# Two chained per-sample channel maps: the last pair stored in blocks of rows, 16 of its channels computed a second time

**Profiler page.** One profiled execution on the slowest core, in us unless ns is written; L12 is line 12 of the kernel. 1 busy time (PEld: TensorE's weight loads), 2 busy tenths in 40 slices (PEclk: granted clock), 3 DMA queues, 4 the chain that ended last, 5 costly groups with the idle time before them and its releaser, 6 DMA issues.

```text
span 640.3 us, 5935 instructions
## 1 busy us (share of the span) xinstructions
PE 538.1 (84%) x2308; PEld 234.1 (37%) x2308; DVE 329.2 (51%) x259; ACT 323.1 (50%) x321; POOL 124.0 (19%) x263
## 2 busy tenths in 40 slices
PE   1899999999889888898898888988988988889870
PEld 0344444444334333333343333333433433334330
DVE  0266666666455455545554555455445544554460
ACT  0466666666455455544554555455445545554450
POOL 2222222222122121221221211212212112122000
PEclk9999999999999999999999999999999999999995
DMA  9999999999999999999999999999999999999996
GB/s 362 434 404 430 431 429 430 432 428 432 434 427 432 433 428 432 433 428 432 432 430 430 433 431 430 430 432 430 431 432 430 429 433 430 430 433 430 429 431 272
DMA packets 18930, 271.81 MB, mean 425 GB/s; under 512 B 2241, under 2 KB 2274, under 8 KB 2274
## 3 DMA queue, kind: packets, MB, share of 16 engines
q1 hardware_dynamic: 9504, 137.37, 50.4%
q10 hardware_dynamic: 9410, 134.26, 49.0%
HBM read 137.40 MB, written 134.22 MB: 424 GB/s over the span
## 4 chain that ended last, share of the span: by engine, by line
DMA 65%; PE 29%; DVE 3%; POOLq 0%; ACT 0%; issue 0%; DVEq 0%; POOL 0%; SPq 0%; ACTq 0%
DMA out_dram<-xt 38%; DMA xt<-in_x_dram 25%; PE acc L160 25%; PE acc L155 4%; DMA w_sb<-in_w_dram 1%; DVE xt L228 1%; DVE xt L230 1%; DVEq L39 0%; ACT L249 0%; POOLq L127 0%; POOLq L130 0%; POOL map0T L137 0%; ACT both L249 0%; POOL map L138 0%; SPq L105 0%
## 5 line engine op out<-in xcount | busy, mean ns | idle before, releaser
L160 PE MATMUL acc<-xt,both 64*128 64x512 f32 x2048 | 472.2, 603 | 69.4 <-DMA xt<-in_x_dram 67.3
L253 ACT ACTIVATE xt<-acc,bias_of 64x1024 f32<-64x1024 f32 x256 | 283.6, 1108 | 282.4 <-PE acc L160 280.1
L228 DVE TENSOR_SCALAR xt<-acc,bias_of 64x1024 f32<-64x1024 f32 x128 | 163.3, 1276 | 279.1 <-PE acc L160 279.1
L160 PEld LDWEIGHTS acc<-xt,both 64*128 64x128 f32 x2048 | 189.6, 187 | 320.7 <-issue 210.8
L230 DVE TENSOR_SCALAR xt<-acc,bias_of 64x1024 f32<-64x1024 f32 x128 | 165.0, 1289 | 1.9
L137 POOL TENSOR_TENSOR map0T<-w0T_sb,ident 128x128 f32<-128x128 f32 x128 | 65.5, 512 | 467.0 <-PE acc L155 455.3
L155 PE MATMUL acc<-map,map0T 128*128 128x256 f32 x256 | 73.3, 409 | 1.0 <-POOL map L138 1.0
L138 POOL TENSOR_TENSOR map<-w_sb,ident 128x128 f32<-128x128 f32 x128 | 65.4, 511 | 0.0
L155 PEld LDWEIGHTS acc<-map,map0T 128*128 128x128 f32 x256 | 43.8, 191 | 52.4 <-issue 36.4
L249 ACT ACTIVATE both<-acc 128x512 f32<-128x512 f32 x64 | 38.2, 597 | 0.7
L249 ACT ACT_TABLE_LOAD x1 | 1.3, 1283 | 17.4 <-PE acc L155 17.4
(11 more groups left out here) (3 smaller groups left out, 0.3 us busy)
## 6 DMA issues: line engine op xcount, KB each, us to landing
xt<-in_x_dram SPq DMA_DIRECT2D x64, 2048.0 KB, 27.0
out_dram<-xt ACTq DMA_DIRECT2D x64, 2048.0 KB, 40.4
w_sb<-in_w_dram SPq DMA_DIRECT2D x1, 2048.0 KB, 9.4
w0T_sb<-in_w0T_dram SPq DMA_DIRECT2D x1, 1024.0 KB, 4.8
cond_sb<-in_conds_dram ACTq DMA_DIRECT2D x1, 1.0 KB
bias_sb<-in_bias_dram ACTq DMA_DIRECT2D x1, 16.0 KB, 9.4
cond_rep<-in_conds_dram ACTq DMA_DIRECT2D x1, 16.0 KB, 11.0
```

The costliest lines, as they stand in the source:

```text
L160: return nc.tensor.matmul(acc[:, j * CHUNK:(j + 1) * CHUNK], both[k * HC:(k + 1) * HC, buf, u, k, :], xt[k * HC:(k + 1) * HC, slot, u * T ...
L228: nc.vector.tensor_scalar(xt[0:HC, q % SLOTS, a:a + HALF], acc0[0:HC, a:a + HALF], bias_of[0:HC, 2 * q:2 * q + 1], None, ALU.add)
L253: return nc.scalar.activation(xt[HC:C, q % SLOTS, v * T + a:v * T + a + HALF], acc1[v * HC:(v + 1) * HC, a:a + HALF], ACT.Identity, bias=b ...
```

**Old kernel.**

| | before |
|---|---|
| time, median of 3 | 642.19 us (642.09 to 642.31) |
| profiled execution: its time, span | 642.1 us, 640.3 us |
| TensorE busy | 538.1 us (84%) |
| VectorE, ScalarE, GpSimd busy | 329.2, 323.1, 124.0 us |
| moved | 271.81 MB, mean 425 GB/s |
| chain that ended last | DMA 65%, PE 29%, DVE 3% |
| stores | 64 of 2048 KB, 40.4 us from issue to landing (median) |
| loads | 64 of 2048 KB, 27.0 us (median) |

**Computes.**

```python
def reference(x, itok_B_0_15, itok_B_0_31, L0_cond_weights, L1_cond_weights, L1_cond_biases):
    ...
        W = weights[condition]
        return jnp.einsum('bct,bcd->bdt', x, W)
    ...
        w = weights[subjects]
        b = biases[subjects]
        out = jnp.einsum('bct,bcd->bdt', x, w)
        return out + jnp.transpose(b, (0, 2, 1))
    x = x + _L0_cond_ref(x, L0_cond_weights, itok_B_0_15)
    x = x + _L1_cond_ref(x, itok_B_0_31, L1_cond_weights, L1_cond_biases)
    return x
```

**Modification.** The last pair is computed in another order of channels: its map's columns and its bias are permuted, so that partition 64k + 32h + 4e + r of a new tile `last` holds what row 64k + 16r + 8h + e of the pair's output needs. It is stored by six transfers in place of one: ScalarE issues, for each h, e from 0 to 3 of sample 0 (16 rows); GpSimd issues e from 5 to 7 of sample 0 (12 rows) and all of sample 1 (32 rows), and ahead of each such two a small copy of five partitions into `aside`, which nothing reads. The eight rows with e = 4 of sample 0, 16 channels, are not stored from `last`. TensorE computes these channels again after the pair, with a map of 16 columns, into the banks of acc0 and acc1 that the first halves have left; VectorE and ScalarE evict them to `spare` by 1024 columns each, and ScalarE issues two stores of them. `last_rows` and `away_rows` are the views of the output that these use. The last store's semaphores are waited for one by one.

```diff
--- before.py
+++ after.py
@@ -35,6 +35,11 @@
     x_pairs = x.rearrange("(q k) (i u) t -> q (k i) (u t)", k=2, u=2)
     out_pairs = out.rearrange("(q k) (i u) t -> q (k i) (u t)", k=2, u=2)
 
+
+    AWAY = 4
+    last_rows = out_pairs[PAIRS - 1, :, :].rearrange("(k r h e) f -> k h e r f", k=2, r=4, h=2)
+    away_rows = out[B - 2, :, :].rearrange("(m e u) t -> e m u t", e=8, u=2)[AWAY, :, :, :]
+
     ctx = ExitStack()
     with ctx:
         def sb(name, shape, dt=fp32):
@@ -55,12 +60,20 @@
         bias_sb = sb("bias_sb", [C, S1])
         biasT = sb("biasT", [S1, 2, HC])
         bias_of = sb("bias_of", [C, B])
+        biasT_last = sb("biasT_last", [S1, C])
+        biasT_away = sb("biasT_away", [S1, 16])
+        bias_last = sb("bias_last", [C, 2])
+        bias_away = sb("bias_away", [16, 2])
+        last = sb("last", [C, 2 * T])
+        spare = sb("spare", [C, T])
+        aside = sb("aside", [5, 2, 32], int32)
         ident = sb("ident", [C, C])
 
         map0T = sb("map0T", [C, 2, 2, 2, HC])
         map1 = sb("map1", [C, 2, 2, 2, HC])
 
         both = sb("both", [C, 2, 2, 2, C])
+        both_away = sb("both_away", [HC, 2, 16])
         xt = sb("xt", [C, SLOTS, 2 * T])
 
         acc0 = pb("acc0", [C, T])
@@ -93,6 +106,17 @@
         hi_out = [sem(f"hi_out{s}") for s in range(SLOTS)]
         x_loaded = [sem(f"x_loaded{q}") for q in range(SLOTS)]
         stored = [sem(f"stored{q}") for q in range(SLOTS)]
+        picked_last = sem("picked_last")
+        picked_away = sem("picked_away")
+        bias_last_ready = sem("bias_last_ready")
+        bias_away_ready = sem("bias_away_ready")
+        away_done = [sem(f"away_done{a}") for a in range(2)]
+        away_out = [sem(f"away_out{a}") for a in range(2)]
+        low_stored = [sem(f"low_stored{h}") for h in range(2)]
+        mid_stored = [sem(f"mid_stored{h}") for h in range(2)]
+        high_stored = [sem(f"high_stored{h}") for h in range(2)]
+        aside_filled = [sem(f"aside_filled{h}") for h in range(2)]
+        away_stored = [sem(f"away_stored{a}") for a in range(2)]
 
         w0T_v = w0T_sb[:, :, :].rearrange("p s (i u) -> p s u i", u=2)
         w1_v = w1_sb[:, :, :].rearrange("p s (i u) -> p s u i", u=2)
@@ -138,6 +162,17 @@
                 added = nc.gpsimd.tensor_tensor(map1[:, q % 2, k, :, :], w1_v[:, bass.ds(i1[b % GROUP], 1), :, :], ident_v, ALU.add)
                 if k == 1:
                     added.then_inc(maps_ready[q % SLOTS], 1)
+            for h in range(2):
+
+                nc.gpsimd.dma_start(aside[:, :, h * 16:(h + 1) * 16],
+                                    row[0:5, 0:64].rearrange("p (a b) -> p a b", a=2)[:, :, 0:16]).then_inc(aside_filled[h], LOAD)
+                if h == 0:
+                    pool.wait_ge(hi_out[SLOTS - 1], 2 * TURNS)
+                at = 32 * h
+                nc.gpsimd.dma_start(last_rows[0, h, AWAY + 1:8, :, :],
+                                    last[at + 4 * AWAY + 4:at + 32, :]).then_inc(mid_stored[h], LOAD)
+                nc.gpsimd.dma_start(last_rows[1, h, :, :, :],
+                                    last[HC + at:HC + at + 32, :]).then_inc(high_stored[h], LOAD)
 
         @block.tensor
         def _(pe):
@@ -148,6 +183,8 @@
             pe.wait_ge(onehot_ready, 1)
             pe.wait_ge(biasT_ready, 1)
             nc.tensor.matmul(acc1[:, 0:B], biasT[:, :, :], onehot[:, :], start=True, stop=True).then_inc(picked, 1)
+            nc.tensor.matmul(acc0[:, CHUNK:CHUNK + 2], biasT_last[:, :], onehot[:, B - 2:B], start=True, stop=True).then_inc(picked_last, 1)
+            nc.tensor.matmul(acc1[0:16, CHUNK:CHUNK + 2], biasT_away[:, :], onehot[:, B - 2:B], start=True, stop=True).then_inc(picked_away, 1)
 
             def combine(slot):
 
@@ -205,6 +242,8 @@
                     pair(s, twos, twos_before if s == 0 else twos, after if wraps else now, loads, begins and s == 0, ends and wraps)
 
             pe.wait_ge(bias_ready, 1)
+            pe.wait_ge(bias_last_ready, 1)
+            pe.wait_ge(bias_away_ready, 1)
             pe.wait_ge(maps_ready[0], 1)
             combine(0)
             group(2, 0, 2, 1, LOAD, True, False)
@@ -212,29 +251,52 @@
                 group(now * 2, now * 2 - 2, now + 1, now, now * LOAD, False, False)
             group(2 * TURNS, 2 * TURNS - 2, TURNS + 1, TURNS, TURNS * LOAD, False, True)
 
+            pe.wait_ge(lo_out[SLOTS - 1], 2 * TURNS)
+            for j in range(T // CHUNK):
+                acc, at = (acc0, acc1)[j // 2], j % 2 * CHUNK
+                for u in range(2):
+                    away = nc.tensor.matmul(acc[0:16, at:at + CHUNK], both_away[:, u, :],
+                                            xt[0:HC, SLOTS - 1, u * T + j * CHUNK:u * T + (j + 1) * CHUNK],
+                                            start=u == 0, stop=u == 1)
+                if j % 2 == 1:
+                    away.then_inc(away_done[j // 2], 1)
+
         @block.vector
         def _(dve):
             dve.wait_ge(row_ready, 1)
             dve.wait_ge(rep_loaded, LOAD)
             nc.vector.tensor_tensor(onehot[:, :], cond_rep[:, :], row[:, :], ALU.is_equal).then_inc(onehot_ready, 1)
             dve.wait_ge(turned, 1)
-            nc.vector.tensor_copy(biasT[:, :, :], acc0[0:S1, 0:C].rearrange("s (i u) -> s u i", u=2)).then_inc(biasT_ready, 1)
+            nc.vector.tensor_copy(biasT[:, :, :], acc0[0:S1, 0:C].rearrange("s (i u) -> s u i", u=2))
+            nc.vector.tensor_copy(biasT_last[:, :].rearrange("c (u s r) -> c u r s", u=2, r=4),
+                                  acc0[0:S1, 0:C].rearrange("c (r s u) -> c u r s", u=2, r=4))
+            nc.vector.tensor_copy(biasT_away[:, :].rearrange("c (m u) -> c m u", u=2),
+                                  acc0[0:S1, 0:C].rearrange("c (m e u) -> c e m u", e=8, u=2)[:, AWAY, :, :]).then_inc(biasT_ready, 1)
             dve.wait_ge(picked, 1)
             nc.vector.tensor_copy(bias_of[:, :], acc1[:, 0:B]).then_inc(bias_ready, 1)
+            dve.wait_ge(picked_last, 1)
+            nc.vector.tensor_copy(bias_last[:, :], acc0[:, CHUNK:CHUNK + 2]).then_inc(bias_last_ready, 1)
+            dve.wait_ge(picked_away, 1)
+            nc.vector.tensor_copy(bias_away[:, :], acc1[0:16, CHUNK:CHUNK + 2]).then_inc(bias_away_ready, 1)
             dve.wait_ge(bias_ready, 1)
 
-            def even_out(q, a):
-
-                nc.vector.tensor_scalar(xt[0:HC, q % SLOTS, a:a + HALF], acc0[0:HC, a:a + HALF],
-                                        bias_of[0:HC, 2 * q:2 * q + 1], None, ALU.add)
-                return nc.vector.tensor_scalar(xt[0:HC, q % SLOTS, T + a:T + a + HALF], acc0[HC:C, a:a + HALF],
-                                               bias_of[HC:C, 2 * q:2 * q + 1], None, ALU.add)
+            def even_out(to, bias, a):
+
+                nc.vector.tensor_scalar(to[0:HC, a:a + HALF], acc0[0:HC, a:a + HALF], bias[0:HC, :], None, ALU.add)
+                return nc.vector.tensor_scalar(to[0:HC, T + a:T + a + HALF], acc0[HC:C, a:a + HALF], bias[HC:C, :], None, ALU.add)
 
             for q in range(PAIRS):
+                to, bias = xt[:, q % SLOTS, :], bias_of[:, 2 * q:2 * q + 1]
+                if q == PAIRS - 1:
+                    dve.wait_ge(bias_last_ready, 1)
+                    to, bias = last[:, :], bias_last[:, 0:1]
                 dve.wait_ge(lo_done0, q + 1)
-                even_out(q, 0).then_inc(lo_out[q % SLOTS], 1)
+                even_out(to, bias, 0).then_inc(lo_out[q % SLOTS], 1)
                 dve.wait_ge(hi_done0, q + 1)
-                even_out(q, HALF).then_inc(hi_out[q % SLOTS], 1)
+                even_out(to, bias, HALF).then_inc(hi_out[q % SLOTS], 1)
+            dve.wait_ge(bias_away_ready, 1)
+            dve.wait_ge(away_done[0], 1)
+            nc.vector.tensor_scalar(spare[0:16, 0:HALF], acc0[0:16, 0:HALF], bias_away[:, 0:1], None, ALU.add).then_inc(away_out[0], 1)
 
         @block.scalar
         def _(act):
@@ -246,27 +308,60 @@
             def copy_maps(q):
 
                 act.wait_ge(combined, q + 1)
+                if q == PAIRS - 1:
+                    crossed = acc1[:, CB:T].rearrange("p (u k c) -> p u k c", u=2, k=2)
+                    for k in range(2):
+                        for u in range(2):
+                            nc.scalar.activation(
+                                both[k * HC:(k + 1) * HC, 1, u, k, :].rearrange("p (v s r) -> p v r s", v=2, r=4),
+                                crossed[k * HC:(k + 1) * HC, u, k, :].rearrange("p (v r s) -> p v r s", v=2, r=4), ACT.Identity)
+                    for u in range(2):
+                        copied = nc.scalar.activation(
+                            both_away[:, u, :].rearrange("p (m v) -> p v m", v=2),
+                            crossed[0:HC, u, 0, :].rearrange("p (v m e) -> p e v m", v=2, e=8)[:, AWAY, :, :], ACT.Identity)
+                    copied.then_inc(both_ready[q % SLOTS], 1)
+                    return
```

(40 more changed lines are left out.)

**After the run.** New time over old: 0.9951, so close to no change.

The changed kernel takes 639.15 us (median of 6 runs, 638.88 to 639.21). The kernel before took 642.23 us beside it (6 runs, 642.03 to 642.74). The ratio is 0.9951, 95% interval 0.9938 to 0.9963: faster by about 0.5%, 3.1 us. The profiled execution took 638.88 us with a span of 637.0 us, against 642.1 and 640.3 us.

A forecast was written before the change was run, and what follows sets the result against it. The prediction took data transfer to bound the kernel, most plainly at its end. Tail gained 3.9 us, less about 0.6 us for spare stores and a few tenths for issues: 3.1 us off, 639.1 us, range 638.0 to 641.3.

The forecast's parts named there:

- The main cause: End of the last store: one transfer engine still has 8 rows to do when fifteen are done; the change takes them away.
- The strongest rival: Last store: wrong engine relieved or GpSimd's blocks fall on others; tail stays, about 643.5 us; slower in all had chance 0.10.
- The size of the tail: End of the last store: single 16 KB packets on one engine from 635.2 to 639.1 us, 3.9 us.
- What is given back: End of the last store: two spare stores cost about 0.6 us, five more GpSimd issues a few tenths.
- The gain: End of the last store: the tail from 635.2 to 639.1 us goes away, 3.9 us gained.
- Off the path: After the last pair: eight extra matmuls, at most 0.9 us each, end about 629 us; eviction and issue by 631.
- A step that missed: Before the last pair: six small map copies delay pair 63 by about 1 us, inside the backlog of 6 us.
- Where the blocks land: Last store: blocks fall on engines as meant, so the 8 rows set aside come from one engine.

**Why the prediction was right, and which of its steps missed.**

**The main cause, as predicted.** The time is set by the last of the 16 transfer engines to finish its part of the last pair's store, and one engine was late. In the kernel before fifteen had ended by 635.68 us and one wrote alone until 639.36 us. The change takes that engine's eight rows of 16 KB (block 4, those with e = 4) away, and the last data ends at 635.93 us, 3.43 us earlier; the span falls by 3.3 us and the median by 3.1 us (642.23 to 639.15). Two runs pin it to that engine. With the eight rows stored from the large tile after all, and row order, two queues and second computation kept, the kernel took 642.70 us. With eight other rows (block 3, e = 3) set aside in their place it took 643.45 us, and the single rows at the end came from GpSimd's queue, which then carried the block in question. So the gain comes neither from fewer rows in the large stores nor from two issuing queues, but from these rows.

**The strongest rival** was that the engine relieved would be the wrong one, with 643.5 us. It did not happen in the change. The kernel that sets block 3 aside is that case, and it took 643.45 us.

**The size of the tail.** The prediction had 3.9 us, read from single packets in slices of 0.41 us. It is 3.68 us between the fifteenth engine and the last. It also said that nearly the whole part of the last store (8 rows) was left to that engine when fifteen were done. Six rows were: 3.68 us at 0.61 us each. The others end one after another from 633.4 to 635.7 us.

**What is given back.** 0.6 us for the spare stores and a few tenths for GpSimd's issues had been counted, 0.8 us in all. In the two profiled executions it is 0.25 us: the last data ends at 635.93 us, where the fifteenth engine had ended at 635.68 us. So this term was put too high by 0.55 us. Without the spare stores the kernel took 638.56 us, 0.6 us less than with them, with intervals that overlap, and its last data ended 0.3 us earlier. The gain was put too high by 0.2 us and what is given back by 0.55 us, so the last data came 3.43 us earlier where 3.1 us had been summed up. Of that the span shows 3.3 us and the medians 3.1 us. That the forecast of 639.1 us meets 639.15 us so closely is in part luck: its terms are off by 0.2 and 0.55 us, and the 0.3 us that the last data gained beyond the forecast do not show in the medians.

**Off the path.** The eight extra matmuls were put at most 0.9 us each, to end about 629 us: they took 7.04 us together, 0.88 each, and ended at 627.9 us. Eviction and issue were over by 630.4 us (forecast 631). All of it lay under transfers that ran to 635.9 us.

**A step that missed.** The six small copies of the last map were said to delay the last pair by about 1 us, inside the backlog. Before, and then in the changed kernel (start us, us, engine, line, operation):

```profile
609.04 3.70 PE L160 MATMUL acc<-xt,both 64*128 64x512 f32 x16
609.24 0.60 ACT L249 ACTIVATE both<-acc 128x512 f32<-128x512 f32 x1
...
608.68 4.03 PE L197 MATMUL acc<-xt,both 64*128 64x512 f32 x16
608.89 1.26 ACT L315 ACTIVATE both<-acc 64x128 f32<-64x128 f32 x4
610.16 0.25 ACT L319 ACTIVATE both_away<-acc 64x16 f32<-64x16 f32 x2
```

The copies do take ScalarE 1.51 us (1.26 and 0.25) in place of 0.60 us for the one copy, but TensorE lost only 0.33 us by it in the pair before (16 instructions of terms in 4.03 us, before 3.70 us), and then still waited 1.08 us for the last load, before 1.43 us. So the last pair was not delayed at all: the wait for a load shrank by what the copies cost.

**Where the blocks land.** That each block of four rows falls on one engine, and the same one for both queues, had been taken as meant. The Trainium skill (DMA: Bandwidth & Descriptors, Why a DMA increments its semaphore by 16 and not by 1) says that a transfer is shared by k engines, the largest k up to 16 that divides the slowest dimension of both its sides; ScalarE's goes to the lowest k engines, and GpSimd's, where k is under 16, to k consecutive ones from a cursor. The runs agree with it as far as they reach: by that rule block 4 lies on the same engine whether ScalarE sends it (last row at 639.57 us) or GpSimd does (last data at 640.05 us), and each time the tail is back. The trace does not number the engines, but the late one can be told by its long rows, shown below: of GpSimd's 96 rows in the kernel that sends block 4 on its queue four are long (0.615 to 0.625 us), and of its 88 in the changed kernel, which leaves block 4 out, none is, all took 0.611 us.

**What makes it late.** It is not the loads of TensorE's instructions, 16 KB each, which also run on the transfer engines: with TensorE's loop written out there were 18 of them in place of 7, and the kernel before took 642.31 us. In the kernel before its lag grows evenly. Of the sixteen semaphore writes at the end of each store, the last comes behind the fifteenth by (us, from the transfer records):

```
last write at        253   312   371   430   479   488   547   606
last after 15th      0.0   0.6   1.0   1.6   2.1   1.7   2.2   2.8
```

That is 0.09 us for each pair of 9.7 us, about 1%, with one step down where the fifteenth itself fell back by 0.5 us. Up to 253 us another engine was as far behind or further. The records also show where the time goes: this engine's rows take longer. From 190 to 290 us, where no instruction load runs, 2629 rows of 16 KB begin. All but 102 take 0.611 to 0.613 us, and these 102 take 0.614 to 0.644 us. No two of the 102 overlap by more than 0.014 us, though together they fill 63 us of the 100: they follow one another as the rows of a single engine do. They are rows of loads and of stores. What they take above 0.611 us is 0.93 us together, 0.09 us for each of these 10.3 pairs, which is the growth of the late engine's lag. At the end of the kernel it is not so: all 221 rows that begin after 626 us, its own among them, take 0.611 us.

**What stays open** is why the rows of this one engine are longer; no run here tells.

**To carry to other kernels.**

This kernel, bound by transfers from start to end, was finished by its slowest transfer engine, not by the mean. In another such kernel look at the last stretches for a share of 0.06, one engine of sixteen, and for single packets one behind the other. If that engine is always the same, give it less of the last store, and check the choice by giving another block away in its place: here the right eight rows gained 3.1 us of 642, and the wrong eight cost 1.3 us. Work that makes this possible, here 7 us of TensorE's time and six copies, cost nothing that the times show while a backlog of transfers covered it. Its own stores were issued 5.6 us before the last data; what a later issue would cost was not tried.

**What was not expected of the hardware.**

- One transfer engine fell behind the others by 0.09 us for each pair of 4 MB moved, over hundreds of microseconds (last write behind the fifteenth: 0.0 us at 253 us, 2.8 us at 606 us). From 190 to 290 us 102 of its rows of 16 KB took 0.614 to 0.644 us, where all other rows took 0.611 to 0.613 us. It was the same block of the last store that it took in the three changed kernels that tell it (block 4 left out, sent by ScalarE, sent by GpSimd).
- Eleven more instruction loads of 16 KB left the time where it was (642.31 against 642.19 us), though the share of busy engines in 634:636 rose from 0.23 to 0.63.
- TensorE's granted clock was 1.00 (the 2.4 GHz level) in 626:630, where TensorE computed 16 columns from 64 rows up to 627.9 us, and 0.50 (1.2 GHz) in the same stretch of the kernel before, where TensorE had been idle since 621.3 us.
